# Splitting the context in a later stage, and the recurrence's product on VectorE: a transformer block on one Trainium2 core

## The chip, the core and the metric

One core of a Trainium2 chip runs the whole program in one launch. The metric is the device time of one execution in microseconds (us); lower is better. The engines are called by the profile's names: PE (TensorE, matrix products), DVE (VectorE), ACT (ScalarE), POOL (GpSimd) and SP (SyncE, which issues most DMAs here).

## What is computed

The reference is a block of two layers on x (4 batches, 512 tokens, 512 channels) and a context `ctx_2048` of the same shape:

```python
x = x + wkv_recurrence(w, u, k=layernorm(x), v=ctx_2048)      # per channel, over 512 tokens
x = x + mixture_of_experts(layernorm(x))                      # 16 experts, 2 per token, and a shared one
x = x + cross_attention(layernorm(x), ctx_2048)               # 16 heads, 4 groups of keys and values, head size 128
x = x + fp8_feed_forward(x)                                   # square of relu, 2048 hidden
```

Two parts matter here. In the recurrence each channel's state decays from token to token and gives y = numerator / denominator; v is the context. In the attention the keys are `rmsnorm(ctx @ Wk + bk)` and the values `ctx @ Wv + bv`. So the context is used twice: as v in the recurrence, and as the input of the keys and values.

## The kernel before

The stages run one behind the other, with a barrier of all engines between them: setup, recurrence (`stage_wkv`), keys and values (`stage_kv`), router, shared expert, routed experts, combination, attention, feed-forward. A product in nearly full precision is made of bf16 parts: an f32 matrix a is split into a high part (a rounded to bf16) and a low part (a minus the high part, as bf16), and a product takes three matmuls, high by high, high by low and low by high.

**The recurrence stage.** Work is cut into 16 steps n = 4b + c: batch b (4 of them), channel block c (4 of 128 channels). Everything lies with channels on the partitions and 512 tokens along them. A step goes through the engines so:

- SP loads v (the context's block, transposed, 128x512 f32) into `v[c]` (L228). Batches 1 to 3 wait till the block of the batch before has been used.
- PE `keys`: six matmuls with one row of the array (L407) put a time ramp into PSUM, four f32 ones (eight records, L411) add the transposed normalised x.
- ACT `exponential`: g = exp(...) (L357), then the context's high part `ctxT_hi` (L359). ACT also normalises x (`normalise`, L346) and makes 1/den by a logarithm and an exponential (`inverse`, L364 and L366).
- POOL `times_v`: f = g * v (L386). POOL `values`: y = num * (1/den) (L380). POOL `split`: `ctxT_lo` = v - ctxT_hi (L391).
- DVE `scans`: q_scan (L293) and s_scan (L296), the two recurrences, then den (L300) and num (L303). DVE `first_token` copies one column of y (L310), and `add` adds the transposed y to x (L315).
- PE `transpose_back`: y back to tokens on partitions (L421).

The order is written by hand in a helper `turns`: in turn n an engine does, one behind the other, its steps with a lag, step n - lag. DVE's turn is scans (lag 2), first_token (3), add (4); POOL's is times_v (1), values (3), split (1); ACT's inverse (3), exponential (1), normalise (0); PE's keys (0), transpose_back (3). Batches 1 to 3 run in a hardware loop. Engines follow one another by semaphores alone. Two buffers of each kind (g, f, scans, num, den, y) tie a step to the one two before it.

**The stage of keys and values.** `ctxT` (both parts, all four batches) and the weights stand in SBUF. Work is cut into 16 groups, n = 4b + g: batch b, and g is both the head group of the keys and the tile of 128 tokens of the values. Per group:

- PE: `keys` (12 matmuls, L1389, over the four channel blocks of the whole batch b, and so all four blocks of `ctxT` high and low of that batch), `values` (12, L1400), `sum_squares` of the group before (2, L1410).
- ACT: the high part of a key two groups back (L1457), evacuation of the keys (L1432), their square (L1437), the high part of the values (L1442), and the root of the group before (L1450, L1453).
- POOL: `square_parts`: high (L1508) and low part (L1510) of the square, then `key_low` of two groups back (L1516).
- DVE: `weight_max`, the largest magnitude of a piece of the feed-forward weights (L1492), `value_bias` (L1475), `value_low` (L1480), `normalise` of the group before (L1487).
- SP, beside it: four pieces `ff` of those weights per batch (L1356, 512 KB each, a buffer is filled again when `weight_max` has read it), zeros into 31 pieces of `slot_rows` (L1360, 512 KB each), and the values out to `v_parts` (L1367).

What holds an engine at a batch's start is nothing but its own steps: `ctxT` has been complete since the stage before.

Of the kernel before, what the change touches and what calls it, by code (L numbers as in the profile page):

```python
# [130 lines left out]
def stage_wkv(nc, X, ctxT, ident, time_row, x, ctx_t, wu_cols, w_row, ff, w_kv):  # L131
# [13 lines left out]
    with ExitStack() as stack:  # L145
# [56 lines left out]

        def turns(eng, *steps):
# [9 lines left out]
            with eng.Fori(1, B) as b:  # L213
                batch(b)
            batch(B)

        with nc.Block() as block:
            @block.sync
            def _(sp):
# [18 lines left out]
                for j in range(len(ff)):  # L238
                    half = slice(j % 2 * KC // 2, (j % 2 + 1) * KC // 2)
                    sp.dma_start(ff[j][:, :].rearrange("p (k c) -> p k c", c=NKV * HD), w_kv[j // 2, :, half, :]  # L240
                                 ).then_inc(w_loaded, 16)
                with sp.Fori(1, B) as b:
                    for c in range(KC):
                        sp.wait_ge(v_split, b * KC + c + 1)
                        sp.wait_ge(v_copied, b * KC + c + 1)
                        load_v(b, c)
# [3 lines left out]
            def _(dve):  # L250
# [70 lines left out]
                dve.wait_ge(decay_ready, 2)  # L321
                turns(dve, (scans, 2), (first_token, 3), (add, 4))

            @block.scalar
            def _(act):
                act.preload_act_table_set("natural_log_exp_and_others")
                act.sem_inc(v_split, KC)
                act.sem_inc(v_copied, KC)
# [43 lines left out]
            def _(pool):  # L372
                pool.sem_inc(nd_done, 2 * LEAD)

                def values(b, c):
                    j, n = c % 2, b * KC + c
                    pool.wait_ge(nd_done, 2 * n + 2 + 2 * LEAD)
                    pool.wait_ge(rec_done, n + 1)
                    pool.wait_ge(yt_ready, n + 1)
                    pool.tensor_tensor(y[j][:, 1:S], num[j][:, 1:S], den[j][:, 1:S], ALU.mult).then_inc(y_ready, 1)  # L380

                def times_v(b, c):
# [5 lines left out]
                def split(b, c):  # L388
                    n = b * KC + c
                    pool.wait_ge(hi_ready, n + 1)  # L390
                    pool.tensor_tensor(ctxT_lo[:, c, bass.ds(b * S, S)], v[c][:, :],  # L391
                                       ctxT_hi[:, c, bass.ds(b * S, S)], ALU.subtract).then_inc(v_split, 1)

                turns(pool, (times_v, 1), (values, 3), (split, 1))

# [867 lines left out]

def stage_kv(nc, ctxT, KT, v_parts, ff, w, bk_cols, bv_rows, kn_w, slot_rows, w_ff, ff_part):

# [11 lines left out]
    with ExitStack() as stack:  # L1277
# [47 lines left out]

        def turns(eng, *steps):

# [7 lines left out]
            batch(0)  # L1335
            with eng.Fori(1, B) as b:
                batch(b)
            batch(B)

        with nc.Block() as block:  # L1340
            @block.sync
            def _(sp):
# [4 lines left out]
                assert fills * Z_ROWS == slot_rows.shape[0] and fills == Z_STEP * B - 1  # L1347

                def pieces(i):
                    for j in range(TPB):  # L1350
                        t = TPB * i + j
                        if isinstance(i, int):
# [4 lines left out]
                    if isinstance(i, int):  # L1357
                        sp.wait_ge(zeros_made, 1)
                    for j in range(1 if isinstance(i, int) else 0, Z_STEP):
                        sp.dma_start(slot_rows[bass.ds((Z_STEP * i + j - 1) * Z_ROWS, Z_ROWS), :]  # L1360
                                     .rearrange("(s p) c -> p s c", p=P), zeros[:, :, :]).then_inc(zeroed, 16)

                def store_v(i):
                    sp.wait_ge(vlo_ready, TPB * (i + 1))
                    for h in range(2):
                        for g in range(NKV):
                            sp.dma_start(v_parts[g, h, :, bass.ds(TPB * i, TPB), :],  # L1367
                                         V[h][:, g, bass.ds(TPB * i, TPB), :]).then_inc(v_stored, 16)

                pieces(0)  # L1370
                with sp.Fori(1, B) as i:
                    pieces(i)
                    store_v(i - 1)
# [5 lines left out]
            def _(pe):  # L1379
# [118 lines left out]
            def _(pool):  # L1498
                pool.sem_inc(sq_lo, LEAD)
                pool.sem_inc(klo_ready, LEAD)  # L1500
                pool.memset(zeros[:, :, :], 0.0).then_inc(zeros_made, 1)

# [15 lines left out]

                turns(pool, (square_parts, 0), (key_low, 2))

# [833 lines left out]
def build(nc, x, ctx_t, wu_cols, w_row, centroids, gate_bias, w_gate_up, w_down, w_table,  # L2354
          w_kv, bk_cols, bv_rows, kn_w, w_q, w_o, bq_cols, qn_w, mask, w_ff, out):
    with ExitStack() as keep:
# [14 lines left out]
        with ExitStack() as attention:  # L2371
            KT = [tensor(attention, f"KT_{h}", [P, NKV, TOK], BF16) for h in ("hi", "lo")]
            with ExitStack() as first:
# [7 lines left out]
                stage_kv(nc, ctxT, KT, v_parts, ff, w_kv_parts, bk_cols, bv_rows, kn_w, slot_rows, w_ff, ff_part)  # L2381
            with ExitStack() as moe:
# [76 lines left out]
```

## Time and profile before

| | us |
|---|---|
| median of 3 runs | 1838.59 |
| lowest, highest | 1835.06, 1839.79 |
| the profiled execution's own time | 1838.83 |
| span of the profile | 1837.2 |
| recurrence stage, from the span's start to its barrier | 0 to about 143 |
| keys and values, to the next barrier | about 143 to 248 |
| busy over the span: PE, DVE, ACT, POOL | 1486.7, 1356.6, 1066.1, 805.5 |

The span is the time from the first to the last instruction that the profile holds; 1.6 us of the execution lie outside of it. Both stages together are a seventh of the program, and each ends at a barrier, so a microsecond gained or lost in one of them is one in the end. A share of busy time is to be read with care: an instruction counts as busy from its start to its end, also where it stands still because another engine holds what it needs.

### The profile page before, as it was taken

To read this page: it belongs to the slowest core of one execution; us is meant where nothing else is said; L and a number is where in the kernel's file an instruction comes from. 1 tells how busy PE (TensorE), PEld (TensorE's weight loads), DVE (VectorE), ACT (ScalarE), POOL (GpSimd) and SP (SyncE) were. 2 spreads that over 40 slices of the span, in tenths; PEclk is the share of its full clock that TensorE was granted. 3 is DMA by queue.
4 is the path that set the end of the run, shared out by engine and by line. 5 is a ranking of instruction groups with operands and counts; after the bars stand their busy time and mean duration, and the time that the engine had idled before them with its cause. 6 is when DMAs were issued, how large, how long until landed. Compare 5 with 4: busy or idle time off the path is not lost. (4 is left out here: it accounts for less than half of the span.)

```text
span 1837.2 us, 35647 instructions
## 1 busy us (share of the span) xinstructions
PE 1486.7 (81%) x9974; PEld 875.3 (48%) x9974; DVE 1356.6 (74%) x2341; ACT 1066.1 (58%) x1917; POOL 805.5 (44%) x637
## 2 busy tenths in 40 slices
PE   4768955799599999704899999999999998806766
PEld 2433435344477777502455555555555555403322
DVE  6996765788477777574488778877877777476698
ACT  3545655222355555304677777777777777344685
POOL 3773657610355555465655336534643543012000
PEclk9558965899799999955999999999999999957988
DMA  4107930642577777452265555555554555310111
GB/s 166 35 29 253 330 121 0 235 143 74 212 283 283 284 288 285 159 165 75 55 133 120 102 102 125 120 104 103 121 126 97 103 104 108 70 46 0 45 47 46
DMA packets 336618, 243.21 MB, mean 132 GB/s; under 512 B 277553, under 2 KB 289841, under 8 KB 330930
## 3 DMA queue, kind: packets, MB, share of 16 engines
q1 hardware_dynamic: 317394, 152.41, 32.7%
q0 software_dynamic: 10736, 73.93, 10.6%
q10 hardware_dynamic: 8432, 16.25, 2.3%
q8 instruction: 18, 0.29, 0.1%
q14 instruction: 38, 0.31, 0.1%
HBM read 121.96 MB, written 53.48 MB: 95 GB/s over the span
## 5 line engine op out<-in xcount | busy, mean ns | idle before, releaser
L1817 ACT ACTIVATE att_prob<-att_s,att_low 128x512 f32<-128x512 f32 x256 | 184.3, 720 | 166.6 <-DVE att_low L1882 165.8
L1891 DVE SCALAR_TENSOR_TENSOR att_p<-att_prob,att_inv,att_p 128x512 bf16<-128x512 f32 x256 | 230.2, 899 | 5.7 <-ACT att_p L1824 1.8
L1882 DVE CUSTOM_DVE_ANT_0 att_s<-att_bank_s,att_nmask 128x512 f32<-128x512 f32 x256 | 175.6, 686 | 58.0 <-PE att_bank_s L1720 55.7
L1734 PE MATMUL att_bank_o<-att_pT,att_V_hi 128*128 128x128 bf16 x2048 | 200.8, 220 | 2.5 <-DMA att_pT<-att_p 2.5
L1734 PEld LDWEIGHTS att_bank_o<-att_pT,att_V_hi 128*128 (+1 forms) x2048 | 168.7, 98 | 62.8 <-DMA att_pT<-att_p 3.9
L1971 POOL TENSOR_TENSOR att_q_lo<-att_qf,att_q_hi 128x512 bf16<-128x512 f32 x64 | 74.6, 1165 | 255.9 <-ACT att_q_hi L1811 255.8
L1734 PE MATMUL att_bank_o<-att_pT,att_V_lo 128*128 128x128 bf16 x1024 | 186.5, 220 | 0.0
L1824 ACT ACTIVATE att_p<-att_prob,att_inv 128x512 bf16<-128x512 f32 x256 | 181.0, 707 | 0.4 <-DVE att_inv L1887 0.4
L1214 POOL TENSOR_TENSOR routed_w_lo<-routed_w_f,routed_w_hi 128x2048 bf16<-128x2048 f32 x31 | 126.3, 4075 | 20.8 <-ACT routed_w_hi L1076 20.1
L1157 DVE TENSOR_TENSOR routed_hid_lo<-routed_hid,routed_hid_hi 128x256 bf16<-128x256 f32 x62 | 99.5, 1604 | 29.3 <-ACT routed_hid_hi L1098 28.7
L1699 PE MATMUL att_bank_q<-xnT_hi,att_wq_hi 128*128 (+1 forms) x256 | 99.0, 387 | 18.3 <-POOL att_wq_lo L2008 18.2
L1076 ACT ACTIVATE routed_w_hi<-routed_w_f 128x1024 bf16<-128x1024 f32 x93 | 97.4, 1050 | 24.3 <-DMA routed_w_f<-w_table,routed_row 13.8
L1720 PE MATMUL att_bank_s<-KT_hi,att_q_hi 128*128 (+1 forms) x256 | 97.6, 381 | 15.8 <-DVE att_low L1882 15.8
L1962 POOL TENSOR_TENSOR att_sq_f<-att_qf 128x512 f32<-128x512 f32 x64 | 68.6, 1072 | 85.3 <-PE att_bank_ss L1710 77.0
L1897 DVE TENSOR_TENSOR att_oT_lo<-att_bank_o,att_oT_hi 128x512 bf16<-128x512 f32 (+1 forms) x64 | 44.3, 692 | 78.0 <-ACT att_oT_hi L1830 78.0
L1734 PEld LDWEIGHTS att_bank_o<-att_pT,att_V_lo 128*128 (+1 forms) x1024 | 100.9, 99 | 0.0
L1748 PE MATMUL att_bank_y<-att_wo_hi,att_oT_hi 128*128 128x512 bf16 x256 | 97.6, 381 | 3.8 <-DVE X L1903 2.4
L1699 PE MATMUL att_bank_q<-xnT_hi,att_wq_lo 128*128 (+1 forms) x256 | 99.0, 387 | 0.0
L1699 PE MATMUL att_bank_q<-xnT_lo,att_wq_hi 128*128 (+1 forms) x256 | 99.0, 387 | 0.0
L1720 PE MATMUL att_bank_s<-KT_hi,att_q_lo 128*128 (+1 forms) x256 | 97.5, 381 | 0.0
L1720 PE MATMUL att_bank_s<-KT_lo,att_q_hi 128*128 (+1 forms) x256 | 97.3, 380 | 0.0
L1748 PE MATMUL att_bank_y<-att_wo_lo,att_oT_hi 128*128 128x512 bf16 x256 | 97.3, 380 | 0.0
(314 smaller groups left out, 4282.9 us busy)
## 6 DMA issues: line engine op xcount, KB each, us to landing
slot_rows<-kv_zeros SPq DMA_DIRECT2D x31, 512.0 KB, 6.1
routed_xr<-slot_rows SPq DMA_DIRECT2D x31, 512.0 KB, 3.9
slot_out<-routed_y ACTq DMA_DIRECT2D x31, 512.0 KB, 2.8
ff<-w_ff SPq DMA_DIRECT2D x16, 512.0 KB, 4.7
shared_ff<-w_ff SPq DMA_DIRECT2D x32, 256.0 KB, 3.9
X<-x SPq DMA_DIRECT2D x4, 1024.0 KB, 9.1
wkv_v<-ctx_t SPq DMA_DIRECT2D x16, 256.0 KB, 2.6
w_ff<-shared_ff SPq DMA_DIRECT2D x32, 128.0 KB, 1.7
```

Source lines behind the costliest of these rows:

```text
L1076: ins = act.activation(w[j][0][:, at], w_f[j][:, at], ACT.Copy)
L1157: dve.tensor_tensor(hid_p[j][f][1][:, :], hid[f][:, :], hid_p[j][f][0][:, :], ALU.subtract).then_inc(lo_ready, 1)
L1214: pool.tensor_tensor(w[j][1][:, 0:GU], w_f[j][:, 0:GU], w[j][0][:, 0:GU], ALU.subtract).then_inc(gu_lo, 1)
L1699: ins = pe.matmul(bank_q[h % 2][:, :], wq[a][:, g % 2 * KC + k, h * HD:(h + 1) * HD], xnT[c][:, k, bass.ds(b * S, S)], start=(k == 0 and a ...
L1720: ins = pe.matmul(bank_s[N % 2][:, :], q[a][:, h, i * P:(i + 1) * P], KT[c][:, it // B, bass.ds(it % B * S, S)], start=(a + c == 0), stop= ...
L1734: ins = pe.matmul(bank_o[h % 2][:, i * P:(i + 1) * P], V[a][:, it % 2 * TPB + k, :], pT[N % SLOTS_P][:, c * TPB + k, :], start=(k == 0 and ...
L1748: ins = pe.matmul(bank_y[:, :], oT[a][:, o_slot(it, h), i * P:(i + 1) * P], wo[c][:, h, :], start=(h == 0 and a + c == 0), stop=(h == GROU ...
L1817: act.activation(prob[N % SLOTS_P][:, :], s[N % SLOTS_S][:, :], ACT.Exp, scale=-1.0, bias=low[:, N:N + 1], accum_out=total[:, N:N + 1]).th ...
L1824: act.activation(p[N % SLOTS_P][:, 0, :], prob[N % SLOTS_P][:, :], ACT.Copy, scale=inv[:, N:N + 1]).then_inc(p_hi, 1)
L1882: dve.tensor_tensor_reduce(s[N % SLOTS_S][:, :], bank_s[N % 2][:, :], nmask[:, N % TPB, :], 1.0, 3.0e38, ALU.add, ALU.min, low[:, N:N + 1] ...
L1891: dve.scalar_tensor_tensor(p[N % SLOTS_P][:, 1, :], prob[N % SLOTS_P][:, :], inv[:, N:N + 1], p[N % SLOTS_P][:, 0, :], ALU.mult, ALU.subtr ...
L1971: pool.tensor_tensor(q[1][:, h, :], qf[h][:, :], q[0][:, h, :], ALU.subtract).then_inc(q_lo, 1)
```

## The change

Two things are moved, both off POOL in the recurrence stage.

1. The low part of the context for batches 1 to 3 (12 of the 16 `split` steps) is no longer made in the recurrence stage. `stage_kv` loads those blocks once more from `ctx_t` into four new buffers `ctx[c]` (12 DMAs of 256 KB on SP's queue), and POOL subtracts there, in a new step `context_low`: in group (b, g) it makes block g of batch b + 1, between `square_parts` and `key_low`. PE's `keys(b, g)` now waits for all four blocks of batch b. SP asks for block c of the batch after next only when POOL has read the buffer, and it stands in one queue with the weight pieces: the loads of batch i + 1 are issued ahead of `pieces(i)`.
2. The product y = num * (1/den) goes from POOL to DVE: DVE's step `values` is the one-column copy and then the product, ahead of `add`. Its lag of 3 is kept.

POOL's and SP's loops over batches 1 to 3 are written out (`unrolled`). In the recurrence SP's reload of `v[c]` waits for the high part and the copy, and for the low part only before batch 1.

```diff
-                with sp.Fori(1, B) as b:
+                for b in range(1, B):
                     for c in range(KC):
-                        sp.wait_ge(v_split, b * KC + c + 1)
+                        if b == 1:
+                            sp.wait_ge(v_split, c + 1)
+                        sp.wait_ge(hi_ready, (b - 1) * KC + c + 1)
                         sp.wait_ge(v_copied, b * KC + c + 1)
                         load_v(b, c)
...
-                def first_token(b, c):
-                    dve.wait_ge(yt_ready, b * KC + c + 1)
-                    dve.tensor_copy(y[c % 2][:, 0:1], v[c][:, 0:1]).then_inc(v_copied, 1)
+                def values(b, c):
+                    j, n = c % 2, b * KC + c
+                    dve.wait_ge(yt_ready, n + 1)
+                    dve.tensor_copy(y[j][:, 0:1], v[c][:, 0:1]).then_inc(v_copied, 1)
+                    dve.wait_ge(rec_done, n + 1)
+                    dve.wait_ge(nd_done, 2 * n + 2 + 2 * LEAD)
+                    dve.tensor_tensor(y[j][:, 1:S], num[j][:, 1:S], den[j][:, 1:S], ALU.mult).then_inc(y_ready, 1)
...
-                turns(dve, (scans, 2), (first_token, 3), (add, 4))
+                turns(dve, (scans, 2), (values, 3), (add, 4))
...
-                turns(pool, (times_v, 1), (values, 3), (split, 1))
+                    if b == 0:
+                        pool.wait_ge(hi_ready, c + 1)
+                        pool.tensor_tensor(ctxT_lo[:, c, 0:S], v[c][:, :], ctxT_hi[:, c, 0:S], ALU.subtract
+                                           ).then_inc(v_split, 1)
+
+                turns(pool, (times_v, 1), (split, 1), unrolled=True)
...
+                def load_context(b):
+                    for c in range(KC):
+                        if b > 1:
+                            sp.wait_ge(ctx_split, KC * (b - 1) + c + 1)
+                        sp.dma_start(ctx[c][:, :], ctx_t[b, c * P:(c + 1) * P, :]).then_inc(ctx_loaded[c], 16)
...
+                load_context(1)
                 pieces(0)
-                with sp.Fori(1, B) as i:
+                for i in range(1, B):
+                    if i + 1 < B:
+                        load_context(i + 1)
                     pieces(i)
                     store_v(i - 1)
...
                 def keys(b, g):
                     n = NKV * b + g
+                    pe.wait_ge(ctx_split, KC * b + KC)
                     pe.wait_ge(kf_ready, n + 1)
...
                 pool.sem_inc(klo_ready, LEAD)
+                pool.sem_inc(ctx_split, KC)
...
+                def context_low(b, c):
+                    if b + 1 < B:
+                        at = slice((b + 1) * S, (b + 2) * S)
+                        pool.wait_ge(ctx_loaded[c], 16 * (b + 1))
+                        pool.tensor_tensor(ctxT[1][:, c, at], ctx[c][:, :], ctxT[0][:, c, at], ALU.subtract
+                                           ).then_inc(ctx_split, 1)
 
-                turns(pool, (square_parts, 0), (key_low, 2))
+                turns(pool, (square_parts, 0), (context_low, 0), (key_low, 2), unrolled=True)
```

DVE in the recurrence's loop, one turn, before:

```order
L293 SCALAR_TENSOR_TENSOR wkv_q_scan<-wkv_decay,wkv_g_state 128x512
L295 REGISTER_ALU
L296 SCALAR_TENSOR_TENSOR wkv_s_scan<-wkv_decay,wkv_f_state 128x512
L299 ISA
L300 SCALAR_TENSOR_TENSOR wkv_den<-wkv_g_state,wkv_ratio,wkv_q_scan 128x512
L302 REGISTER_ALU
L303 SCALAR_TENSOR_TENSOR wkv_num<-wkv_f_state,wkv_ratio,wkv_s_scan 128x512
L310 COPY wkv_y<-wkv_v 128x1
L315 ISA
L315 TENSOR_TENSOR X<-wkv_py,X 128x4x128
```

and changed:

```order
L299 SCALAR_TENSOR_TENSOR wkv_q_scan<-wkv_decay,wkv_g_state 128x512
L301 REGISTER_ALU
L302 SCALAR_TENSOR_TENSOR wkv_s_scan<-wkv_decay,wkv_f_state 128x512
L305 ISA
L306 SCALAR_TENSOR_TENSOR wkv_den<-wkv_g_state,wkv_ratio,wkv_q_scan 128x512
L308 REGISTER_ALU
L309 SCALAR_TENSOR_TENSOR wkv_num<-wkv_f_state,wkv_ratio,wkv_s_scan 128x512
L317 COPY wkv_y<-wkv_v 128x1
L319 ISA
L320 TENSOR_TENSOR wkv_y<-wkv_num,wkv_den 128x511
L325 ISA
L325 TENSOR_TENSOR X<-wkv_py,X 128x4x128
```

One product has come between the copy and the addition; POOL's rows of the recurrence are from its fifth step on nothing but f.

POOL in the stage of keys and values, the end of batch 0, before (groups 2 and 3, and the branch into the loop):

```order
L1508 CAST kv_sq_hi<-kv_sq_f 128x512
L1510 TENSOR_TENSOR kv_sq_lo<-kv_sq_f,kv_sq_hi 128x512
L1516 TENSOR_TENSOR KT_lo<-kv_kn,KT_hi 128x512
L1508 CAST kv_sq_hi<-kv_sq_f 128x512
L1510 TENSOR_TENSOR kv_sq_lo<-kv_sq_f,kv_sq_hi 128x512
L1516 TENSOR_TENSOR KT_lo<-kv_kn,KT_hi 128x512
L1336 UNCONDITIONAL_BRANCH
```

and changed:

```order
L1528 CAST kv_sq_hi<-kv_sq_f 128x512
L1530 TENSOR_TENSOR kv_sq_lo<-kv_sq_f,kv_sq_hi 128x512
L1543 TENSOR_TENSOR ctxT_lo<-kv_ctx,ctxT_hi 128x512
L1536 TENSOR_TENSOR KT_lo<-kv_kn,KT_hi 128x512
L1528 CAST kv_sq_hi<-kv_sq_f 128x512
L1530 TENSOR_TENSOR kv_sq_lo<-kv_sq_f,kv_sq_hi 128x512
L1543 TENSOR_TENSOR ctxT_lo<-kv_ctx,ctxT_hi 128x512
L1536 TENSOR_TENSOR KT_lo<-kv_kn,KT_hi 128x512
```

The subtraction of the context stands where `KT_lo` stood, behind the low part of the square, and the fourth one of a batch stands in the batch's last group.

## Rows read from the trace of the kernel before

**Rows 1.** Busy time by stretch: length, then PE PEld DVE ACT POOL, PEclk, DMA, GB/s.
```profile
78.00:103.00 25.00, 21.13 (x65) 11.10 (x64) 25.00 (x21) 13.94 (x29) 20.69 (x11) 0.50 0.12 42
197.00:219.00 22.00, 22.00 (x104) 9.98 (x103) 16.45 (x17) 14.03 (x25) 13.43 (x12) 1.00 0.92 327
```

**Rows 2.** Timeline of DVE, one turn of the recurrence: start, length in us.
```profile
84.78 1.21 DVE L293 TENSOR_TENSOR_SCAN wkv_q_scan<-wkv_decay,wkv_g_state 128x512 f32<-128x512 f32 x1
...
85.91 2.22 DVE L296 TENSOR_TENSOR_SCAN wkv_s_scan<-wkv_decay,wkv_f_state 128x512 f32<-128x512 f32 x1
...
88.04 1.69 DVE L300 SCALAR_TENSOR_TENSOR wkv_den<-wkv_g_state,wkv_ratio,wkv_q_scan 128x512 f32<-128x512 f32 x1
...
89.65 1.64 DVE L303 SCALAR_TENSOR_TENSOR wkv_num<-wkv_f_state,wkv_ratio,wkv_s_scan 128x512 f32<-128x512 f32 x1
...
91.28 0.67 DVE L315 TENSOR_TENSOR X<-wkv_py,X 128x512 f32 x1
...
91.87 1.21 DVE L293 TENSOR_TENSOR_SCAN wkv_q_scan<-wkv_decay,wkv_g_state 128x512 f32<-128x512 f32 x1
```

**Rows 3.** Timeline of POOL in the same turn.
```profile
85.08 1.96 POOL L386 TENSOR_TENSOR wkv_f_state<-wkv_g_state,wkv_v 128x512 f32<-128x512 f32 x1 [1.44 <-ACT wkv_g_state L357]
...
87.00 2.18 POOL L380 TENSOR_TENSOR wkv_y<-wkv_num,wkv_den 128x511 f32<-128x511 f32 x1
...
89.14 1.60 POOL L391 TENSOR_TENSOR ctxT_lo<-wkv_v,ctxT_hi 128x512 f32 x1
```

**Rows 4.** Timeline of DVE, the q scans of steps 4 and 15, and the last turn.
```profile
56.36 1.21 DVE L293 TENSOR_TENSOR_SCAN wkv_q_scan<-wkv_decay,wkv_g_state 128x512 f32<-128x512 f32 x1
...
134.48 1.85 DVE L293 TENSOR_TENSOR_SCAN wkv_q_scan<-wkv_decay,wkv_g_state 128x512 f32<-128x512 f32 x1
136.25 1.20 DVE L296 TENSOR_TENSOR_SCAN wkv_s_scan<-wkv_decay,wkv_f_state 128x512 f32<-128x512 f32 x1
137.36 0.72 DVE L300 SCALAR_TENSOR_TENSOR wkv_den<-wkv_g_state,wkv_ratio,wkv_q_scan 128x512 f32<-128x512 f32 x1
```

**Rows 5.** Timeline of DVE, keys and values: an f32 operation of two SBUF inputs.
```profile
162.05 0.69 DVE L1480 TENSOR_TENSOR kv_V_lo<-kv_vf,kv_V_hi 128x512 bf16<-128x512 f32 x1 [0.70 <-ACT kv_V_hi L1442]
```

**Rows 6.** Timeline of PE, one turn of the recurrence, its first and last pieces.
```profile
91.41 1.12 PE L421 MATMUL wkv_py<-ident,wkv_y 128*128 128x128 f32 x4 [1.24 <-DVE wkv_y L310]
...
95.12 2.08 PE L411 MATMUL wkv_pk<-ident,wkv_xn 128*128 128x128 f32 x8
```

**Rows 7.** Timeline of PE, the first key matmul of batches 1 and 3.
```profile
172.12 0.38 PE L1389 MATMUL kv_bank_k<-ctxT_hi,w_kv_hi 128*128 x1
...
217.01 0.38 PE L1389 MATMUL kv_bank_k<-ctxT_hi,w_kv_hi 128*128 x1
```

**Rows 8.** Timeline of POOL, `KT_lo` behind the low square of groups 3, 6, 11.
```profile
174.21 1.60 POOL L1516 TENSOR_TENSOR KT_lo<-kv_kn,KT_hi 128x512 bf16<-128x512 f32 x1
...
192.12 1.60 POOL L1516 TENSOR_TENSOR KT_lo<-kv_kn,KT_hi 128x512 f32 x1
...
219.39 1.61 POOL L1516 TENSOR_TENSOR KT_lo<-kv_kn,KT_hi 128x512 f32 x1
```

**Rows 9.** Timeline of PE, two waits between warm and later work (idle in brackets).
```profile
242.58 0.39 PE L1410 MATMUL kv_bank_ss<-kv_sq_hi,kv_ones 128*128 128x512 bf16 x1 [2.96 <-POOL kv_sq_lo L1510]
...
887.35 0.61 PE L1710 MATMUL att_bank_ss<-att_sq_hi,att_ones 128*128 128x512 bf16 x1 [3.93 <-POOL att_sq_lo L1967]
```

**Rows 10.** PE by stretch: length, busy, granted clock, DMA share, GB/s.
```profile
242.50:243.00 0.50, 0.42 (x2) 1.00 0.82 268
...
887.35:891.35 4.00, 4.00 (x10) 0.50 0.00 0
891.35:893.35 2.00, 2.00 (x8) 0.71 0.00 0
148.45:151.65 3.20, 3.20 (x8) 0.50 0.98 298
```

**Rows 11.** DMA issues of the page: size, median us to landing.
```profile
ff<-w_ff SPq DMA_DIRECT2D x16, 512.0 KB, 4.7
```

More of the change, by code:

```diff
@@ L201, in stage_wkv, with turns @@
         x_added = m.sem("x_added")
-        def turns(eng, *steps):
+        def turns(eng, *steps, unrolled=False):
             def batch(b):
@@ L212, in turns @@
             batch(0)
-            with eng.Fori(1, B) as b:
-                batch(b)
+            if unrolled:
+                for b in range(1, B):
+                    batch(b)
+            else:
+                with eng.Fori(1, B) as b:
+                    batch(b)
             batch(B)
@@ L241, in _ @@
                                  ).then_inc(w_loaded, 16)
-                with sp.Fori(1, B) as b:
+                for b in range(1, B):
                     for c in range(KC):
-                        sp.wait_ge(v_split, b * KC + c + 1)
+                        if b == 1:
+                            sp.wait_ge(v_split, c + 1)
+                        sp.wait_ge(hi_ready, (b - 1) * KC + c + 1)
                         sp.wait_ge(v_copied, b * KC + c + 1)
@@ L326, in _ @@
                 act.preload_act_table_set("natural_log_exp_and_others")
-                act.sem_inc(v_split, KC)
                 act.sem_inc(v_copied, KC)
@@ L373, in _ @@
                 pool.sem_inc(nd_done, 2 * LEAD)
[L375 to L380, printed above, removed]
                 def times_v(b, c):
@@ L388, in split @@
                 def split(b, c):
[L389 to L392, printed above, removed]
-                turns(pool, (times_v, 1), (values, 3), (split, 1))
+                    if b == 0:
[3 more added lines that the diff above has]
+                turns(pool, (times_v, 1), (split, 1), unrolled=True)
             @block.tensor
@@ L1261, in _, with stage_kv @@
                     dve.bn_stats(stats[:, t, :], X[:, t, :]).then_inc(stats_ready, 1)
-def stage_kv(nc, ctxT, KT, v_parts, ff, w, bk_cols, bv_rows, kn_w, slot_rows, w_ff, ff_part):
+def stage_kv(nc, ctxT, ctx_t, KT, v_parts, ff, w, bk_cols, bv_rows, kn_w, slot_rows, w_ff, ff_part):
     W_PIECE = w_ff.shape[1] // NT
@@ L1282, in stage_kv @@
         eps = m.sb("eps", [P, 1], F32)
+        ctx = [m.sb(f"ctx{c}", [P, S], F32) for c in range(KC)]
+        ctx_loaded = [m.sem(f"ctx_loaded{c}") for c in range(KC)]
+        ctx_split = m.sem("ctx_split")
         ones = m.sb("ones", [P, P], BF16)
@@ L1324, in weights, with turns @@
                     [w[h][:, j // 2, j % 2 * KC // 2:(j % 2 + 1) * KC // 2, :] for h in range(2)])
-        def turns(eng, *steps):
+        def turns(eng, *steps, unrolled=False):
             def batch(b):
@@ L1335, in turns @@
             batch(0)
-            with eng.Fori(1, B) as b:
-                batch(b)
+            if unrolled:
+                for b in range(1, B):
+                    batch(b)
+            else:
+                with eng.Fori(1, B) as b:
+                    batch(b)
             batch(B)
@@ L1351, in pieces @@
                         t = TPB * i + j
-                        if isinstance(i, int):
+                        if i == 0:
                             sp.wait_ge(w_split, j + 1)
@@ L1356, in pieces @@
                         sp.dma_start(ff[j][:, :], w_ff[:, bass.ds(t * W_PIECE, W_PIECE)]).then_inc(ff_loaded[j], 16)
-                    if isinstance(i, int):
+                    if i == 0:
                         sp.wait_ge(zeros_made, 1)
-                    for j in range(1 if isinstance(i, int) else 0, Z_STEP):
+                    for j in range(1 if i == 0 else 0, Z_STEP):
                         sp.dma_start(slot_rows[bass.ds((Z_STEP * i + j - 1) * Z_ROWS, Z_ROWS), :]
@@ L2380, in build @@
                     stage_wkv(nc, X, ctxT, ident, time_row, x, ctx_t, wu_cols, w_row, ff, w_kv)
-                stage_kv(nc, ctxT, KT, v_parts, ff, w_kv_parts, bk_cols, bv_rows, kn_w, slot_rows, w_ff, ff_part)
+                stage_kv(nc, ctxT, ctx_t, KT, v_parts, ff, w_kv_parts, bk_cols, bv_rows, kn_w, slot_rows, w_ff, ff_part)
             with ExitStack() as moe:
```

## The prediction

> **What bounds the two stages now.** I read four views, in this order. First the busy times by stretch: in the steady recurrence DVE is busy all 25.00 of 25.00 us, PE 21.13 at the half clock (0.50), POOL 20.69; in the stage of keys and values PE is busy all 22.00 of 22.00 us at full clock, DVE 16.45, POOL 13.43 [rows 1]. So the change relieves the bound of the first stage and loads two engines beside the bound of the second. Second the timeline of DVE over one turn of the recurrence: s_scan, den and num follow one another without a gap, but take 2.22, 1.69 and 1.64 us [rows 2], where the stage's last turn, with POOL quiet, has 1.20 us for s_scan and 0.72 for den [rows 4]. Third POOL beside it [rows 3]: f ends at 87.04 and s_scan, issued at 85.91, ends 1.09 us later, at 88.13; y, issued at 87.00, ends 1.05 after that, at 89.18; den, issued at 88.04, ends at 89.73; the split ends at 90.74, num at 91.29. The two take turns on something only one can hold, and each of POOL's three operations costs DVE about a microsecond. Fourth PE's and POOL's timelines where a batch of keys begins [rows 7, 8].
>
> **Term 1: the recurrence's turn.** An operation of DVE starts about 0.08 us before the one ahead ends (84.78 + 1.21 against 85.91). So without POOL a turn is: q 1.13, s 1.12, den 0.64, num 0.66, copy 0.07, add 0.59; together 4.21. The turn now takes (134.48 - 56.36)/11 = 7.10 [rows 4]; POOL's three blocks are the other 2.89, 1.01 for s_scan (2.13 between starts against 1.12), 0.97 for den, 0.91 for num [rows 2]. Two of them go, y's and the split's. The product on DVE is new. Bounds: below 0.6, an f32 operation on two SBUF tiles (0.69 busy [rows 5]) less the overlap; above 1.6, should POOL's f get in ahead of it as num shows. I take 0.61, since f is issued by g's arrival, long before: g is ready just after q begins, as now (POOL starts f 0.30 us into q [rows 2, 3]), because g hangs on den, the inverse and num of the turn before, and these move with DVE. So f still blocks s_scan once. The new turn is 4.21 + 0.61 + 1.02 = 5.84; I take 5.86.
>
> Is another engine slower than that? PE's turn runs from 91.41 to 95.12 + 2.08 = 97.20 without a gap between its three pieces, 5.79 us at the half clock [rows 6]. That is 0.07 below. PE can therefore stay at the half clock without being the bound, but nothing would be left; each 0.1 us of slip costs 1.1 us over 11 turns. Eleven turns save 11 x 1.24 = 13.6 us.
>
> The turns of batch 0 keep their splits. Estimated from the same blocks, the turn from q of step 3 to q of step 4 is already the new one (1.2 us), the one ahead of it still has a split and loses some 0.6 us, the earlier ones nothing: 1.9, counted up to q of step 4. In the end q of step 15 is held 0.64 us by y of step 13 (1.85 against 1.21 [rows 4]); with the product and its semaphore on one engine I take 0.8. **Term 1 in all: -16.3 us**, between -17.5 and -14.5.
>
> **Term 2: PE waits at three batch starts.** POOL makes the fourth block of batch b + 1 in the last group of batch b, behind the low square of that group. PE wants it a group earlier than POOL's work is due today. At the first boundary PE starts the new keys at 172.12; POOL finishes the low square and issues its next operation at 174.21, which ends at 175.81 [rows 7, 8]. That operation is `KT_lo`, of the same shape and kinds as `context_low`, which takes its place: PE would start at 175.87, **3.75 us late**. At the third, 217.01 against 219.39 + 1.61 = 221.00 + 0.06: 4.05 late. The second lies between (3.9). PE has no slack in this stage [rows 1], so all of it is lost: +11.7. Bounds: POOL runs in a pattern of two groups; had the boundary met the other half, it would be 192.12 + 1.60 against a start of 194.56 - 5.61 = 188.95 (5.61 us is PE's group: (217.01 - 172.12)/8), 4.8 us. Below: after each wait the chain of ACT, DVE and POOL has caught up, and lags less for some groups; 3.4. So +10.2 to +14.4.
>
> **Term 3: the clock after the wait.** PE idle for 2.96 us came back at clock 1.00 [rows 9, 10]; idle for 3.93 us it came back at 0.50, stayed there for 4.00 us and most of 1.2 more (0.71 over the next 2.00) [rows 9, 10]. The waits of term 2 lie on the upper side of the gap between those rows. A restart at the half clock costs half of the time spent there: 5.2/2 = 2.6 us there, 3.20/2 = 1.6 at this stage's own start [rows 10]; I take 2.1. I count two of the three waits as long enough: +4.2, between 0 and 7.8. TensorE: Matmul & The Clock Gate in the Trainium skill, Part 1, says that the throttled state is the default and activity releases it; by this rule taken strictly all three restarts would be throttled, and the sum 2.1 higher.
>
> **What costs nothing, and its cover.** The 12 context loads are 3.1 MB more; the loads of batch 1 go out at once, of batch 2 group by group, needed a batch later. The weight pieces are more exposed: SP now issues all four of a batch only after the fourth subtraction, since it waits for it in order. The first is then issued near 176 and lands 4.7 us later [rows 11], at about 181; DVE's `weight_max` waits for it at the head of its queue, with `value_bias`, `value_low` and `normalise` behind. But the values it would bias come from a PE that itself restarted at 175.9 and needs nearly a group for them, about 181.1. The maximum itself may show behind it; PE misses its bank only two groups on. Cover: PE's own wait. If that were gone, this would be the next wait, some 3 us. POOL gets 12 operations of 1.0 to 1.6 us, 13.4 + 4 x 1.3 = 18.6 of 22 us; DVE 16.45 + 4 x 1.0 = 20.5. Both stay below 22. The stage's tail has no subtractions in its last batch. Loops written out cost and give nothing that I can find in a row.
>
> **Sum.** -16.3 + 11.7 + 4.2 = **-0.4 us** against the profiled execution's 1838.83, so 1838.4; that execution lies 0.24 over the median of 1838.59, so I predict **1838.2**. What the first stage gains, the second gives back. Ends: -17.5 + 10.2 + 0 = -7.3 (1831) and -14.5 + 14.4 + 7.8 = +7.7 (1846).
>
> **Rivals.** A measurement can tell 0.3% from no change, 5.5 us: faster is below 1833.1, slower above 1844.1.
>
> *A. The waits at the batch starts do not arise, or are made up.* For: three of the four blocks are there in time. Against: POOL's step waits for the low square of its own group, which rests on keys that PE has only then finished, in a fixed order [rows 7, 8]. The time would be -16.3 + 1 or so: 1823.5. Chance 0.10.
>
> *B. The clock holds through all three waits, and the waits are at their short end.* -16.3 + 11 = -5.3: 1833.3. It lies at the limit; half of its 0.14 counts as faster.
>
> *C. The port makes the second stage's chain the bound (slower).* DVE is busy 16.45 of 22 us, 4.2 in a group of 5.61, and idle for 1.4 [rows 1]; a third POOL operation in each group can block it for another 1.0. It decides as soon as the block doesn't fall into that idle time, which stands where DVE waits for others and not where POOL runs. Price: with 0.55 us of each block left over, 12 x 0.55 = 6.6 on top of -0.4: 1844.8. Against: 1.0 still fits into 1.4. Chance 0.14. SBUF — State Buffer in the Trainium skill, "SBUF: two separate sides", has the mechanism: DVE operations with two SBUF inputs and GpSimd's share one port pair, an exclusive lock held for the whole instruction. By it each of the 12 subtractions can cost DVE its full length, as the recurrence's rows do show (about 1.0 us each), and the product now on DVE still excludes f.
>
> *D. The waits meet the long half of POOL's pattern and every restart is cold and long (slower).* -16.3 + 14.4 + 7.8 = +5.9: 1844.7. Chance 0.12, three quarters of it over the limit.
>
> *E. PE at the half clock becomes the first stage's bound.* A turn of 6.3 in place of 5.86 gives 11 x 0.44 = 4.8 back: 1843. Rows 6 leave 0.07 us. Chance 0.08, half of it slower.
>
> The even exchange, with its own bounds, has the remaining 0.42. **Chances:** faster 0.10 + 0.07 + 0.03 from the forecast's lower end = 0.20; slower 0.11 + 0.09 + 0.04 + 0.03 = 0.27; within 0.3%, 0.53. **Range 1830 to 1847:** it holds all cases but A and the tails.
>
> **What the profile after would show.** Term 1: q scans 5.8 to 5.9 us apart in batches 1 to 3, s_scan still near 2.2, den and num back near 0.72, the first barrier near 127 instead of 143. Term 2: three waits of PE on POOL's subtraction of 3.4 to 4.8 us. Term 3: key matmuls behind them at 0.63 in place of 0.38 us. If the three waits are absent, or the turn is above 6.1, or PE waits elsewhere in the second stage, the prediction is wrong in that step.

## The result, and the profile after

| | before | after |
|---|---|---|
| median of the runs, us | 1837.37 (1835.06 to 1839.79, 8 runs) | 1842.06 (1841.20 to 1843.66, 8 runs) |
| profiled execution, us | 1838.83, span 1837.2 | 1841.49, span 1839.7 |
| first key matmul starts at | 148.45 | 131.75 |
| router's first own load (`centroids`) is issued at | 248.56 | 252.50 |
| between the two: the stage of keys and values | 100.11 | 120.75 |

The changed kernel takes 1.0028 of the time of the one before (95% interval 1.0017 to 1.0039): **4.7 us slower**, where -0.4 was forecast. The range held the time; the sign was not foreseen. Beside the experiments the kernel before ran three times more in series of 17 to 21, with medians of 1839.13, 1837.87 and 1838.14: medians taken at different times are good to 1 or 2 us. In the profiled executions the first stage is 16.70 us shorter, the second 20.64 us longer: +3.94 where the router begins. What follows is the same code in both and took 1588.6 us before and 1587.2 after; over the profiled executions of this study it lies between 1586.1 and 1588.6, so this difference is not shown to be the change's. The profiled executions differ by 2.7 us in all, the medians by 4.7; "The sum" below comes back to this.

The first stage in the timeline of DVE, one turn of the changed kernel (start, length in us):

```profile
59.78 1.21 DVE L299 TENSOR_TENSOR_SCAN wkv_q_scan<-wkv_decay,wkv_g_state 128x512 f32<-128x512 f32 x1
60.91 2.22 DVE L302 TENSOR_TENSOR_SCAN wkv_s_scan<-wkv_decay,wkv_f_state 128x512 f32<-128x512 f32 x1
63.05 0.72 DVE L306 SCALAR_TENSOR_TENSOR wkv_den<-wkv_g_state,wkv_ratio,wkv_q_scan 128x512 f32<-128x512 f32 x1
63.70 0.74 DVE L309 SCALAR_TENSOR_TENSOR wkv_num<-wkv_f_state,wkv_ratio,wkv_s_scan 128x512 f32<-128x512 f32 x1
64.36 0.14 DVE L317 COPY wkv_y<-wkv_v 128x1 f32<-128x1 f32 x1
64.42 0.68 DVE L320 TENSOR_TENSOR wkv_y<-wkv_num,wkv_den 128x511 f32<-128x511 f32 x1
65.02 0.68 DVE L325 TENSOR_TENSOR X<-wkv_py,X 128x512 f32 x1
65.62 1.21 DVE L299 TENSOR_TENSOR_SCAN wkv_q_scan<-wkv_decay,wkv_g_state 128x512 f32<-128x512 f32 x1
```

q follows q after 5.84 us, against 7.10 [rows 2, 4]. den and num are back at 0.72 and 0.74 from 1.69 and 1.64; s_scan still takes 2.22, beside POOL's one operation left.

The second stage, POOL and PE at the three batch starts. POOL's timeline:

```profile
157.56 1.15 POOL L1530 TENSOR_TENSOR kv_sq_lo<-kv_sq_f,kv_sq_hi 128x512 bf16<-128x512 f32 x1
158.68 1.60 POOL L1543 TENSOR_TENSOR ctxT_lo<-kv_ctx,ctxT_hi 128x512 bf16<-128x512 f32 x1
...
186.09 1.64 POOL L1530 TENSOR_TENSOR kv_sq_lo<-kv_sq_f,kv_sq_hi 128x512 bf16<-128x512 f32 x1
187.69 1.59 POOL L1543 TENSOR_TENSOR ctxT_lo<-kv_ctx,ctxT_hi 128x512 bf16<-128x512 f32 x1
...
217.09 1.60 POOL L1543 TENSOR_TENSOR ctxT_lo<-kv_ctx,ctxT_hi 128x512 bf16<-128x512 f32 x1
```

PE's timeline, the last matmul of a batch and the first of the next (in brackets the idle time ahead and what ended it):

```profile
156.38 0.38 PE L1429 MATMUL kv_bank_ss<-kv_sq_lo,kv_ones 128*128 128x512 bf16 x1
160.51 0.39 PE L1408 MATMUL kv_bank_k<-ctxT_hi,w_kv_hi 128*128 x1 [3.76 <-POOL ctxT_lo L1543]
...
184.44 0.38 PE L1429 MATMUL kv_bank_ss<-kv_sq_lo,kv_ones 128*128 128x512 bf16 x1
189.52 0.61 PE L1408 MATMUL kv_bank_k<-ctxT_hi,w_kv_hi 128*128 x1 [4.70 <-POOL ctxT_lo L1543]
...
214.71 0.38 PE L1429 MATMUL kv_bank_ss<-kv_sq_lo,kv_ones 128*128 128x512 bf16 x1
218.92 0.39 PE L1408 MATMUL kv_bank_k<-ctxT_hi,w_kv_hi 128*128 x1 [3.83 <-POOL ctxT_lo L1543]
```

Each wait ends when POOL's subtraction ends: 158.68 + 1.60 = 160.28, and PE is at work 0.23 us later. Matmuls of these groups start 0.22 us apart, so PE could have gone on at 156.60, 184.66 and 214.93; from there the waits are 3.91, 4.86 and 3.99, **12.8 us**.

The clock behind them, in busy times by stretch (length, PE PEld DVE ACT POOL, granted clock, DMA share, GB/s); one row lies between the first two waits, the last is the stage's own start:

```profile
160.51:161.38 0.87, 0.87 (x4) 0.40 (x5) 0.31 (x1) 0.41 (x1) 0.87 (x1) 1.00 0.17 28
161.38:164.77 3.39, 3.39 (x10) 1.15 (x8) 0.00 (x0) 0.23 (x1) 0.46 (x1) 0.50 0.94 283
189.52:195.46 5.94, 5.94 (x14) 2.10 (x15) 1.22 (x1) 0.50 (x1) 0.87 (x1) 0.50 0.83 250
164.77:184.00 19.23, 19.23 (x90) 8.75 (x89) 14.03 (x13) 11.17 (x19) 12.89 (x11) 1.00 1.02 372
218.92:219.36 0.44, 0.44 (x2) 0.21 (x3) 0.44 (x2) 0.00 (x0) 0.44 (x1) 1.00 1.06 410
219.36:222.99 3.63, 3.63 (x10) 1.27 (x9) 1.00 (x1) 0.63 (x1) 0.89 (x1) 0.53 1.05 407
131.75:137.26 5.51, 5.50 (x14) 1.88 (x15) 3.39 (x3) 0.38 (x2) 0.00 (x0) 0.50 0.95 311
```

All three restarts run at 1.2 GHz (clock 0.50) for a while. Matmuls start 0.43 us apart there and 0.22 us apart at full clock, so half of such a stretch is lost: (3.39 + 5.94 + 3.63)/2 = **6.5 us**. The first and third restart are at full clock for their first 0.87 and 0.44 us, and fall then. The stage's own start is slow for 5.51 us in place of 3.20 [rows 10], 1.15 us more. The 20.64 us are 12.8 + 6.5 + 1.15, and 0.2 is left. Between the waits PE is busy 19.23 of 19.23 us at full clock. The 1.15 is a difference between two executions: experiment 6, the kernel before with its loops written out, has a slow start of 5.3 us.

### The profile page after: what moved, and what is told of

It is laid out like the page before. It is cut to its first block and busy times, and to the rows that moved or that the text cites. A ratio compares the mean times of both kernels' runs of the same rounds, so it can differ in the third digit from the quotient of the medians.

```text
span 1839.7 us, 35401 instructions
## 1 busy us (share of the span) xinstructions
PE 1492.0 (81%) x9974; PEld 874.9 (48%) x9974; DVE 1340.9 (73%) x2357; ACT 1066.7 (58%) x1917; POOL 766.0 (42%) x621
```

## The experiments

Two theories at the outset. *Mine*: the stage of keys and values loses its time at the three batch starts alone, to the wait for the fourth block and to the clock behind it. *The rival*: POOL's twelve extra operations, or the later weight pieces, slow DVE throughout the stage (case C of the prediction, and its "next wait").

**1. POOL makes the block first in its turn (e1_ctx_first).**

```diff
-                turns(pool, (square_parts, 0), (context_low, 0), (key_low, 2), unrolled=True)
+                turns(pool, (context_low, 0), (square_parts, 0), (key_low, 2), unrolled=True)
```

> The changed kernel with one thing moved: POOL makes the context's low block at the head of its turn, ahead of the square's parts, where it otherwise waits 1.2 to 2.8 us for ACT's square. My theory (the three waits of PE on that block, 12.3 us in the profile after, and the half clock behind them, about 6.3 us, are what the second stage gives back): the waits fall under 0.5 us each, no restart is at the half clock, keys and values take some 18 us less than in the changed kernel, time about 1842 - 18 = 1824, so about 13 us under the kernel before. Rival 1 (port lock or 12 more operations on POOL make the chain of ACT, DVE and POOL the bound): groups of more than 5.61 us also without the waits, time 1830 or more. Rival 2 (the weight pieces, which DVE waits for at the start of a batch, 11.5 us in all, take the waits' place): PE waits 2 to 4 us in each batch on a bank that DVE frees, time 1830 to 1835.

Measured: 1823.78 us (1822.33 to 1825.14), 0.9929 [0.9916, 0.9943] of before. The waits of PE in the stage (total us, times, longest), then two rows of PE's timeline:

```profile
PE kv_bank_ss L1429 <- POOL kv_sq_lo L1530: 3.2, 1, 3.2
PE kv_bank_k L1408 <- POOL ctxT_lo L1543: 0.4, 1, 0.4
```

```profile
156.14 0.38 PE L1429 MATMUL kv_bank_ss<-kv_sq_lo,kv_ones 128*128 128x512 bf16 x1
156.36 0.38 PE L1408 MATMUL kv_bank_k<-ctxT_hi,w_kv_hi 128*128 x1
```

The order of two operations on one engine is worth 18 us. The stage is 101.74 us long (132.12 to 233.86), with the same twelve extra operations of POOL and the same twelve loads; behind the slow start every group takes 5.61 or 5.62 us, as before, but for the last ones of batches 1 and 2 (6.14 and 5.85). The changed kernel itself has PE busy 19.23 of 19.23 us between two waits. Rival C is refuted.

**2. PE kept busy in the waits (e2_warm_pe).** The waits stay; 16 matmuls into a spare bank stand ahead of them.

```diff
+                    if g == 0 and not (isinstance(b, int) and b == 0):
+                        for _ in range(WARM):
+                            pe.matmul(bank_warm[:, :], ones[:, :], ctxT[0][:, 0, bass.ds(b * S, S)],
+                                      start=True, stop=True)
```

> The changed kernel with 16 matmuls more (3.5 us at full clock, into a bank that nobody reads) ahead of PE's wait at the start of batches 1, 2 and 3; the waits themselves are as in the changed kernel. It prices the clock alone. My theory: the wait ends when it did, the clock stays at full through it, and the 6.3 us that the slow matmuls behind the three waits cost are won: 1842 - 6 = 1836. Rival (the clock behind a wait costs less, since the chain behind PE is what ends the group anyway; the loss is in the waits and in later ones): at most 2 us won, 1840 to 1842.

Measured: 1835.75 us (1833.07 to 1837.37), 0.9988 [0.9978, 0.9998]. PE's timeline, its three batch starts:

```profile
156.46 3.62 PE L1408 MATMUL kv_bank_warm<-ctxT_hi,kv_ones 128*128 x16
160.28 0.39 PE L1414 MATMUL kv_bank_k<-ctxT_hi,w_kv_hi 128*128 x1 [0.20 <-POOL ctxT_lo L1549]
...
182.74 3.62 PE L1408 MATMUL kv_bank_warm<-ctxT_hi,kv_ones 128*128 x16
186.59 0.39 PE L1414 MATMUL kv_bank_k<-ctxT_hi,w_kv_hi 128*128 x1 [0.23 <-POOL ctxT_lo L1549]
...
209.04 3.62 PE L1408 MATMUL kv_bank_warm<-ctxT_hi,kv_ones 128*128 x16
213.87 0.39 PE L1414 MATMUL kv_bank_k<-ctxT_hi,w_kv_hi 128*128 x1 [1.21 <-POOL ctxT_lo L1549]
```

The useful work stands still as long as in the changed kernel: 3.82 + 3.85 + 4.83 = 12.5 us. But every key matmul behind it takes 0.38 us, and the stage takes 114.02 us in place of 120.75: 6.7 less, which is the 6.5 that the slow stretches account for. The waits are 0.3 shorter, so 6.4 is the clock's. It is a cost of its own, beside the waits.

**3 and 4. Each half of the change alone.** e3_product_only is the kernel before with the product on DVE (the diff's `values`, and nothing else). e4_split_moved_only is the changed kernel with the product back on POOL.

> The kernel before with the product y on DVE and nothing else changed; all 16 low blocks stay in the recurrence. My theory (each POOL operation blocks DVE for about 1 us, the product costs 0.6 on DVE): a turn of 4.21 + 0.61 + 1.01 + 0.97 = 6.8 us against 7.10, 11 turns give 3.3 us, with the ends about 4: 1837.4 - 4 = 1833.5. Rival (contention is in proportion to POOL's busy time and the product itself is slowed by it): turn of 7.1 or more, no gain.

Measured: 1831.45 us (1830.35 to 1832.30), 0.9968 [0.9957, 0.9980].

> The changed kernel with the product back on POOL: only the low blocks are moved. My theory: a turn of 7.10 - 0.9 = 6.2 us, 11 turns give 9.9 us, second stage as in the changed kernel (+20.6 us), so about 1837.4 - 10 + 20.6 = 1848, some 5 us slower than the changed kernel. Rival (the second stage's loss depends on the state in which the first leaves the clock and the queues): the second stage differs by over 3 us from the changed kernel's.

Measured: 1847.62 us (1845.46 to 1848.94), 1.0055 [1.0041, 1.0069]. DVE's timeline of the two, product alone first:

```profile
88.70 1.21 DVE L293 TENSOR_TENSOR_SCAN wkv_q_scan<-wkv_decay,wkv_g_state 128x512 f32<-128x512 f32 x1
89.83 2.22 DVE L296 TENSOR_TENSOR_SCAN wkv_s_scan<-wkv_decay,wkv_f_state 128x512 f32<-128x512 f32 x1
91.97 1.57 DVE L300 SCALAR_TENSOR_TENSOR wkv_den<-wkv_g_state,wkv_ratio,wkv_q_scan 128x512 f32<-128x512 f32 x1
93.47 0.74 DVE L303 SCALAR_TENSOR_TENSOR wkv_num<-wkv_f_state,wkv_ratio,wkv_s_scan 128x512 f32<-128x512 f32 x1
```

```profile
86.12 1.21 DVE L299 TENSOR_TENSOR_SCAN wkv_q_scan<-wkv_decay,wkv_g_state 128x512 f32<-128x512 f32 x1
87.26 2.22 DVE L302 TENSOR_TENSOR_SCAN wkv_s_scan<-wkv_decay,wkv_f_state 128x512 f32<-128x512 f32 x1
89.39 1.68 DVE L306 SCALAR_TENSOR_TENSOR wkv_den<-wkv_g_state,wkv_ratio,wkv_q_scan 128x512 f32<-128x512 f32 x1
91.00 0.74 DVE L309 SCALAR_TENSOR_TENSOR wkv_num<-wkv_f_state,wkv_ratio,wkv_s_scan 128x512 f32<-128x512 f32 x1
```

With either of POOL's two operations left beside f, s_scan and one of the next two are blocked; with both, all three [rows 2]. The turns are 6.69 and 6.20 us: the product's move saves 0.41 (1.0 of blocking, paid with 0.60 on DVE), the split's move 0.90. The first stage is 6.0 and 10.8 us shorter, together 16.8, and the whole change has 16.7. The stage of keys and values takes 101.4 us in the first and 120.5 in the second, against 100.1 before: the loss of the second stage belongs to the moved subtraction, and the product alone is a gain of some 6 us. (The 1.3 us of the first are a slow start of 5.7 us in place of 3.2.)

**5. Is it the weight pieces? (e5_ff_first, e6_ctx_ff_first)** SP asks for the weight pieces of a batch ahead of its context loads, in the changed kernel and in the first experiment's.

```diff
-                    pieces(i)
+                    zero_pieces(i)
```

(`pieces` is split into `weight_pieces` and `zero_pieces`; the first is called ahead of `load_context(i + 1)`, `weight_pieces(0)` ahead of `zero_pieces(0)`.)

> The changed kernel with SP's order altered: the four weight pieces of a batch are issued ahead of the context loads of the next batch, so they no longer stand behind SP's wait for POOL's fourth subtraction. My theory (PE's own wait covers DVE's wait for the pieces; that wait, 11.5 us in three pieces, is off the path): DVE's waits for the pieces all but vanish, PE's three waits stay between 3.7 and 4.8, time within 1.5 us of the changed kernel's 1842. Rival (DVE's wait at the head of its queue makes the key chain late, so that the second and third waits of PE are longer for it, 4.7 against 3.8): the waits and the time fall by 3 us or more.

Measured: 1842.31 us (1840.31 to 1843.75), 1.0023 [1.0014, 1.0032].

> Both orders: POOL's context block at the head of its turn, and SP's weight pieces ahead of its context loads. My theory: with the context block first PE waited 0.4 us and DVE 1.5 us for weight pieces in all, so there is at most 1 us to win: 1823 to 1824. Rival (the pieces become the next wait, some 3 us, once PE's waits are gone): 1821 or less.

Measured: 1823.09 us (1821.34 to 1823.70), 0.9915 [0.9901, 0.9928]. DVE's waits on the pieces in the changed kernel, and with the pieces first:

```profile
DVE ff_part L1511 <- DMA ff<-w_ff: 11.5, 3, 5.5
```

```profile
DVE ff_part L1515 <- DMA ff<-w_ff: 2.5, 1, 2.5
```

Nine us less waiting on DVE, PE's three waits no shorter (13.3 us in all, against 12.3), and no difference in time: the wait of 11.5 us stands beside PE's own and costs nothing. It is a good example of a large wait in a profile that is worth nothing. With the wait of PE gone, the loads' order makes 0.7 us by the medians, inside the spread of these runs (by the ratios, 0.9929 and 0.9915, up to 2.6). The profiled executions speak against a gain: the stage is 101.07 us in place of 101.74, and its slow start is 1.3 us shorter (3.27 against 4.59), which is worth the same 0.7. DVE's wait for the pieces is 1.5 us in experiment 1 already. The prediction had put down some 3 us for this next wait.

**6. The loops written out alone (e7_unroll_only).** The kernel before, with POOL's and SP's loops written out in both stages.

> The kernel before with POOL's and SP's loops over batches 1 to 3 written out in both stages, and nothing moved. My theory: costs and gives nothing, within 1 us of the kernel before. Rival (the longer code must be fetched, or loops cost at their branches): 2 us or more either way.

Measured: 1838.41 us (1837.39 to 1840.89), 1.0004 [0.9995, 1.0013]. Nothing, as assumed.

**7. The third of POOL's operations too (e8_f_on_dve).** The first experiment's kernel, with f = g * v made by DVE ahead of its scans. POOL is then idle in batches 1 to 3 of the recurrence.

```diff
+                    dve.wait_ge(v_loaded[c], b * 16 + 16)
+                    dve.tensor_tensor(f_state[j][:, :], g_state[j][:, :], v[c][:, :], ALU.mult).then_inc(fst_ready, 1)
...
-                turns(pool, (times_v, 1), (split, 1), unrolled=True)
+                turns(pool, (split, 1), unrolled=True)
```

> The version with the context block first, and the last product of POOL in the recurrence (f = g * v) on DVE too. It doubles the test of what a POOL operation costs DVE. My theory (1.02 us blocked, 0.61 of own work): DVE's turn falls from 5.84 to 5.43; PE at the half clock needs 5.79, so the turn is 5.4 where PE is at full clock and 5.8 where not; 1 to 4.5 us less than 1824. Rival (the product on DVE is longer than 0.61, or the chain g, f, s through one engine now waits): turn of 5.84 or more, no gain.

Measured: 1816.99 us (1816.59 to 1818.38), 0.9884 [0.9869, 0.9899]. It gained 6.8 us over the first experiment, more than the 1 to 4.5 expected. DVE's timeline of one turn:

```profile
85.21 0.69 DVE L300 TENSOR_TENSOR wkv_f_state<-wkv_g_state,wkv_v 128x512 f32<-128x512 f32 x1
85.81 1.23 DVE L301 TENSOR_TENSOR_SCAN wkv_q_scan<-wkv_decay,wkv_g_state 128x512 f32<-128x512 f32 x1
86.94 1.21 DVE L304 TENSOR_TENSOR_SCAN wkv_s_scan<-wkv_decay,wkv_f_state 128x512 f32<-128x512 f32 x1
88.06 0.73 DVE L308 SCALAR_TENSOR_TENSOR wkv_den<-wkv_g_state,wkv_ratio,wkv_q_scan 128x512 f32<-128x512 f32 x1
...
91.22 1.23 DVE L301 TENSOR_TENSOR_SCAN wkv_q_scan<-wkv_decay,wkv_g_state 128x512 f32<-128x512 f32 x1
```

s_scan takes 1.21 us, in place of the 2.22 of every other version's loop, and the turn is 5.41. 11 turns save 11 x 0.43 = 4.7 us; the first key matmul comes at 126.1 in place of 132.1, so 1.3 more were saved outside these eleven turns. The expectation had 5.8 us for turns with PE at the half clock; they came at 5.41 there too (granted clock 0.50, PE and DVE both busy 10.00 of 10.00 us): 
```profile
80.00:90.00 10.00, 10.00 (x33) 5.42 (x32) 10.00 (x15) 7.06 (x15) 0.00 (x0) 0.50 0.15 45
```

```profile
85.08 1.06 PE L419 MATMUL wkv_py<-ident,wkv_y 128*128 128x128 f32 x4
...
90.61 1.06 PE L419 MATMUL wkv_py<-ident,wkv_y 128*128 128x128 f32 x4
```

PE's own turn is 5.53 us from start to start at the half clock, and not the 5.79 of the prediction, which took the last piece to its end; the 0.12 over DVE's 5.41 did not reach DVE. This is the fastest kernel of the study: 20.9 us under the one before.

**8. Fewer matmuls in the waits (e9_warm_4, e10_warm_1)** The second experiment's kernel with 4 matmuls and with 1 in place of 16. My theory was that the length of the idle time decides.

> The changed kernel with 4 matmuls into a spare bank ahead of the first key matmul of batches 1 to 3 (the earlier run had 16, which filled the waits). They take 1.5 us of each wait, so PE still sits idle for about 2.3, 3.2 and 2.3 us of the 3.76, 4.70 and 3.83. Theory (the idle time's length decides whether the clock comes back halved; 2.96 us did not do it in the kernel before, 3.76 us did in the changed one): the key matmuls behind the two short waits take 0.38 us, the one behind 3.2 us may go either way; about 1837 us, 5 to 6 below the changed kernel, waits together about 7.8 us. Rival (PE needs to be busy nearly throughout; a short burst in the middle is not enough): matmuls of 0.63 us behind each wait, and 1842 us as the changed kernel.

Measured: 1841.70 us (1838.21 to 1843.08), 1.0017 [1.0008, 1.0026].

> The same with 1 such matmul: PE sits idle for about 3.4, 4.3 and 3.4 us. Theory (length of the idle time, with its edge between 2.96 and 3.76 us): the middle restart is at the half clock as in the changed kernel (about 3 us lost), the other two are beside the edge, so between 1838.5 and 1842 us. Rival (the number of matmuls ahead doesn't matter, the restart is halved whenever the wait is there): 1842 us.

Measured: 1841.81 us (1839.16 to 1843.03), 1.0020 [1.0011, 1.0029]. PE's timeline with 4:

```profile
155.86 1.03 PE L1408 MATMUL kv_bank_warm<-ctxT_hi,kv_ones 128*128 x4
159.68 0.61 PE L1414 MATMUL kv_bank_k<-ctxT_hi,w_kv_hi 128*128 x1 [2.79 <-POOL ctxT_lo L1549]
```

The four take 1.03 us, not 1.5 (they start 0.22 apart), so 2.79 us of idle time are left, and the first matmul behind it is at half clock at once, as it was not behind 3.76 us in the changed kernel. The three slow stretches last some 3.2, 5.0 and 6.0 us, as long together as in the changed kernel (14.2 against 13.0). With 1 matmul the idle times are 3.44, 4.45 and 4.45 us, and all three restarts are halved from their first matmul. The four matmuls are not what makes the short wait slow, either. The wait of 2.96 us at the stage's end, on which the theory rests [rows 9], is there in experiments 6 and 3 as well (experiment 6 first):

```profile
244.14 0.61 PE L1418 MATMUL kv_bank_ss<-kv_sq_hi,kv_ones 128*128 128x512 bf16 x1 [2.96 <-POOL kv_sq_lo L1518]
```

```profile
237.72 0.61 PE L1407 MATMUL kv_bank_ss<-kv_sq_hi,kv_ones 128*128 128x512 bf16 x1 [2.97 <-POOL kv_sq_lo L1507]
```

0.61 us is the half clock; the kernel before had 0.39 behind the same wait. **My theory fell**: the length of the idle time right ahead does not decide by itself whether, and when, the clock falls. Of the rival, this is shown: behind 16 matmuls and 0.20 to 1.21 us idle the first matmul takes 0.39 us, behind 4 or 1 in the same waits 0.60 or 0.61.

## Why the prediction was wrong

**Term 1 was right.** -16.3 forecast, -16.70 measured; turn 5.86 against 5.84. Its bound by PE was read too high (5.79 for 5.53, experiment 7), which left the term as it was. The accounting by blocks (one operation of POOL costs DVE 0.9 to 1.0 us, and f alone remains) held in five kernels: turns of 7.10, 6.69, 6.20, 5.84 and 5.41 us for POOL's three operations, two (twice), one and none. SBUF — State Buffer in the Trainium skill, "SBUF: two separate sides", calls the shared port an exclusive lock for the whole instruction, and s_scan at 2.22 us beside f and 1.21 without it agree.

**Term 2 was right in mechanism and 1.1 too small.** 3.75, 3.9 and 4.05 were forecast, 3.91, 4.86 and 3.99 came. The second boundary met the long wait, which the text had as its upper bound (4.8). In experiment 4 and the first kernel of experiment 5, which have the same second stage but for the loads' order in the latter, the third boundary has it too (idle 3.75, 4.78 and 4.77 or 4.76 us), so the term is known to a microsecond at best. Reading the time of an operation that isn't there from one of the same shape in its place (`KT_lo` [rows 8]) was good to 0.2 us in the other two.

**Term 3 is the step that failed.** I counted "two of the three waits as long enough", at 2.1 us each: 4.2. All three restarts were slow, and cost 1.7, 3.0 and 1.8: 6.5. The size was right (6.5/3 = 2.2), the count was not. It came from [rows 9, 10]: 2.96 us idle, clock 1.00 behind it, against 0.50 behind 3.93 us. But that row covers 0.50 us and two matmuls, behind which PE stopped. The changed kernel shows that so short a look proves nothing: behind 3.76 us the clock was 1.00 for 0.87 us, behind 3.83 us for 0.44, and fell after that. And it was one execution: the same wait of 2.96 us came back at the half clock in experiments 3 and 6, and 2.79 us in experiment 8. The rule of the Trainium skill that I had set beside the sum (TensorE: Matmul & The Clock Gate, Part 1: throttled is the default, activity releases it) gave 2.1 us more. All three restarts were slow, as it has it, but two of them began at full clock, which it does not say. The same part of the Trainium skill says that the number of slow matmuls of one kernel differs from run to run; the traces agree, between kernels with the same waits: 3.39, 5.94 and 3.63 us in the changed kernel, 2.9, 4.7 and 5.9 in experiment 4, 3.6, 5.1 and 6.0 in the first kernel of experiment 5.

**One thing the sum lacked**: the stage's own start is at half clock too, and that stretch was 3.20 us long before and 5.51 after, 1.15 us lost. I had taken this start as a price for the others and not asked what it does itself. But no run shows that the change makes it longer. It lasts 5.7 us with the product alone moved and 5.3 with nothing moved (experiments 3 and 6). With the change's subtraction it lasts 5.4 us in experiment 2 and 2.8 to 4.6 in experiments 1, 4, 5, 7 and 8. So it differs between executions, by up to 1.4 us of time.

**The sum.** -16.7 + 12.8 + 6.5 + 1.15 + 0.2 = +3.95, against -16.3 + 11.7 + 4.2 = -0.4. Of the 4.35 between them the restarts make 2.3, the start 1.15, the waits 1.1 and the rest 0.2, less 0.4 that term 1 gave more. With the right count of restarts alone the forecast would have been +1.7: the sign, and a third of the size. An estimate for an ordinary execution, with the waits and stretches of experiments 4 and 5 (13.8 and about 7.0) and no difference at the start, is -16.7 + 13.8 + 7.0 + 0.2 = +4.3, near the 4.7 of the medians. No term was far off; the two large ones of opposite sign cancelled, so the small one decided the sign. The outcome still lies inside the band of 0.3% (5.5 us) to which the text gave 0.53. That is the width of the band and not merit: a sum of +16 and -16 with terms known to 2 us could not tell an even exchange from a loss of 5.

**The rivals.** A (no waits) was false of this change, but its price was right: made true by experiment 1 it gives 1823.78 against 1823.5. B (the clock holds) is false; made true by experiment 2 it gives 1835.75, where B, with waits 1.5 us shorter, said 1833.3. C (DVE's port in the second stage) is refuted by experiment 1. D (long half, all cold, 1844.7) was the nearest to what happened: one boundary on the long half instead of three, all three restarts cold. E (PE at half clock bounds the first stage) did not arise: the changed kernel's turn is 5.84 us where the clock is 0.50, with DVE busy 12.00 of 12.00 us, and experiment 7 has 5.41 at 0.50:

```profile
100.00:112.00 12.00, 11.86 (x38) 6.42 (x37) 12.00 (x16) 8.14 (x17) 3.16 (x2) 0.50 0.15 44
```

**Not settled.** Why the fall comes at once behind one wait and some matmuls later behind another of the same length (3.75 us in experiments 4 and 5, 3.76 in the changed kernel), why the same 2.96 us end at either clock, and what sets the length of a slow stretch was not resolved. Only one execution of each kernel was profiled, so how often each case comes is not known.

## What to carry to other kernels

When work is moved to a slack engine, ask in which place of that engine's turn it stands and when its result is wanted: here the last of four blocks was ready one group too late, and changing places with the operation ahead of it turned 4.7 us lost into 13 gained. Price a wait of TensorE of three to five microseconds as its length and a stretch at half clock behind it (here 1.4 to 3.0 us lost each), and take no single row with full clock behind a like wait as proof of the contrary. Before believing that a large wait costs something, look whether the bounding engine waits at the same time (11.5 us of DVE's wait for DMA were worth nothing).

## What was unexpected of the hardware

- The same wait can end at either clock: 2.96 us idle, then a matmul of 0.39 us in one kernel and of 0.61 us in the same kernel with its loops written out.
- A restart can run at full clock for its first 0.4 to 0.9 us (two and four matmuls) and be halved only then, for another 3.4 and 3.6 us.
- Four matmuls ahead of 2.79 us of idle time changed nothing in the restart; sixteen, filling the wait, kept the full clock, and what they save (6.3 us over three waits, 1842.06 to 1835.75) is had with results that nobody uses.
- An operation that takes DVE 0.6 us of its time costs it 0.9 to 1.0 us when POOL makes it beside an operation of DVE on two SBUF inputs. In the recurrence DVE was fastest doing all three of POOL's operations itself: 5.41 us a turn against 7.10.
